# Prologue of a cross-attention kernel: the first keys written ahead of the queries, and batch 1's keys projected earlier

## The chip, the cores and the metric

One core of a Trainium2 chip runs the whole kernel. The metric is the device time of one execution in microseconds (us), here the median of three runs. TensorE multiplies matrices, VectorE and GpSimd do elementwise work and reductions, ScalarE does activations and copies, and SyncE issues every DMA of this kernel. The engines wait for one another on semaphores.

## The reference

32 batches of 64 queries attend to 1601 context rows each (16 heads of 8 values), then comes a small self attention and an expert layer. The change lies in the first part:

```python
x = x + _L0_xattn_ref(_layernorm(x, axis=-1), ctx_1024, ctx_1024, mask, Wq, bq, Wk, bk, Wv, bv, Wo, bo)

def _L0_xattn_ref(query, key, value, mask, Wq, bq, Wk, bk, Wv, bv, Wo, bo):
    q = _split_heads(query @ Wq.T + bq)
    k = _split_heads(key @ Wk.T + bk)
    v = _split_heads(value @ Wv.T + bv)
    scores = jnp.einsum('bhqd,bhkd->bhqk', q, k) / math.sqrt(DH)
    scores = jnp.where(mask[:, None, :, :], scores, jnp.float32(1e-09))
    attn = jax.nn.softmax(scores, axis=-1)
    x = jnp.einsum('bhqk,bhkd->bhqd', attn, v)
    return x.transpose(0, 2, 1, 3).reshape(B, -1, H * DH) @ Wo.T + bo
```

## The kernel before

The product of queries and keys is made in bf16, but at the precision of float32: every query and key is split into three bf16 parts, and six combinations of parts are laid side by side on the partitions ("slots"). Since a slot sits on other partitions than the projection's output, parts go through a scratch in HBM and come back: queries through `q_scr`, keys through `k_scr`.

**The loop.** A list of positions (`pos` from `FIRST` = -26) sets for each engine what it does at each one. There are 13 tiles of keys a batch. At each position TensorE makes the scores of one tile (L811), the values product of the tile before (L828), one projection of a later batch (keys L771, values L778) and some steps of row maxima of the next batch (L793), which VectorE reduces (L643). A batch's maxima take 16 steps. Out of them VectorE's `split_m` (L652 to L664) makes three bf16 parts, TensorE turns them into rows (`m_rows`, L801), ScalarE copies them, and SyncE moves them into the queries; only then do that batch's scores begin. Batch 0's first score tile stands at position 0, its maxima at -17 to -6, its `m_rows` at -4, and behind it the maxima of batch 1.

**The prologue**, on which the change works, is written out by hand, engine by engine:

- `QueryPhase` normalises x and transposes and projects it in four groups of 512 queries (`tensor`, L211 and L217; ScalarE L188, L191). VectorE splits each group in four steps (L153 to L159) and checks a quarter of its half of the mask (`fmin`, L162); ScalarE sums its own (`sum_mask`, L200).
- The keys of batches 0 and 1 are projected on TensorE (`k_proj`), copied by ScalarE with the bias (`evac_k`, L576), and split by GpSimd in four chunks of four steps (`split_k`, L513 to L518) into `kparts`, of which there is one. `split_k` of batch 1 waits until `write_k(0)` has landed.
- `write_k` (L406) writes `kparts` to `k_scr`; `read_k` (L416) reads six slots back into a buffer `kst`. Reads are paced: from the third on, each waits until the one two before it has landed. `store_q` (L111) and `load_qc` (L392) are the same two ways for queries, once for the first 512 and once for the rest; the rest is loaded late in the loop.
- `check_mask` joins the mask's results (L170 to L175), `count_true` adds them up over the partitions (L224), and `read_flag` writes 1 or 0 to `flag_i` (L180). Every engine loads the flag and branches: a loop for a mask that is true everywhere, which is what runs, or another.
- GpSimd also fills two buffers `kst` with ones (L500), the second time behind the splits of batch 1 and the mask's results.

Of the kernel before, what the change touches and what calls it, by code (L numbers as in the profile page):

```python
# [14 lines left out]
P = 128  # L15
NB, SQ, SK, D = 32, 64, 1601, 128
# [16 lines left out]
NCH = 4  # L33
# [28 lines left out]
class QueryPhase:  # L62
# [137 lines left out]
        nc.scalar.activation(words.bitcast(BF16), words, ACT.Copy, accum_out=self.fsum[:, g:g + 1])\  # L200
            .then_inc(self.fsum_done, 1)

    def tensor(self, pe):
        nc, ps_t, ps_q, xn = self.nc, self.room["ps_t"], self.room["ps_q"], self.room["xn"]
        pe.wait_ge(self.w_in, 48)
        for g in range(4):
            pe.wait_ge(self.xn_done, 4 * g + 4)
            if g >= 2:
                pe.wait_ge(self.tr_evac, g - 1)
            for t in range(4 * g, 4 * g + 4):  # L210
                last = nc.tensor.transpose(ps_t[g % 2][:, (t % 4) * P:(t % 4 + 1) * P], xn[:, t * D:(t + 1) * D],  # L211
                                           self.keep["ident"][:, :])
            last.then_inc(self.tr_done, 1)
            pe.wait_ge(self.tr_evac, g + 1)
            if g >= 2:
                pe.wait_ge(self.q_evac, g - 1)
            nc.tensor.matmul(ps_q[g % 2], self.wq[:, :], self.room["xnT"][:, 512 * g:512 * g + 512],  # L217
                             start=True, stop=True).then_inc(self.q_done, 1)

    def count_true(self, pe):  # L220

# [52 lines left out]
def cross_attention(nc, keep, drams, w, late_in):  # L274
# [5 lines left out]
    q_scr, k_scr, ident, ident_b, att = (keep[n] for n in ("q_scr", "k_scr", "ident", "ident_b", "att"))  # L280
    with ExitStack() as ctx:
# [99 lines left out]
        def sync_program(sp):  # L381
            def load_ctx(b, buf):
                sp.dma_start(ctxT[buf][:, :], ctx_d[b, :, :]).then_inc(ctx_in[buf], 16)

            def load_qc(first):

                lo, hi = (0, 512) if first else (512, TOK)
                sp.wait_ge(query.q_stored[0 if first else 1], NSLOT * 16)
                sp.wait_ge(qc_zero, 1 if first else 2)
                for j in range(NSLOT):  # L390
                    src = q_scr[j, :, :, :, lo:hi].rearrange("a r p n -> (a r) p n")
                    sp.dma_start(qc[rows_of(j), :, lo:hi], src).then_inc(q_in, 16)  # L392
# [7 lines left out]
            def write_k(b, first):  # L400

                if not first:
                    for part in kst_in:
                        sp.wait_ge(part, b * 48)
                sp.wait_ge(k_split, b * 4 + 4)
                sp.dma_start(k_scr[:, :, :, :, 0:SK].rearrange("s a r p n -> (a r p) s n"),  # L406
                             kparts[:, :, 0:SK]).then_inc(k_scr_in, 16)

            def read_k(b, buf):

                sp.wait_ge(k_scr_in, b * 16 + 16)
                for j, part in enumerate(K_OF_SLOT):
                    if j >= 2:
                        sp.wait_ge(kst_in[j % 2], b * 48 + 16 * (j // 2))
                    src = k_scr[part, :, :, :, 0:SK].rearrange("a r p n -> (a r) p n")
                    sp.dma_start(kst[buf][rows_of(j), :, 0:SK], src).then_inc(kst_in[j % 2], 16)  # L416
# [17 lines left out]
            query.load_mask(sp)  # L434
            load_ctx(1, 1)
            load_ctx(2, 2)
            query.store_q(sp, True)
            load_qc(True)
            sp.wait_ge(ones_in[0], 1)
            write_k(0, True)  # L440
            read_k(0, 0)
            query.store_q(sp, False)
            with sp.If(query.all_true(sp)):
                write_k(1, False)
# [2 lines left out]
                for pos in range(FIRST, LAST):  # L447
# [4 lines left out]
                    for off, what in LOADS.items():  # L452
                        b = batch_at(pos, off)
# [112 lines left out]
        def scalar_program(act):  # L566
            def evac_k(b, j, first, bank=misc):

                lo, hi = CH[j]
                w = hi - lo  # L570
                act.wait_ge(k_done, b * 4 + (j + 1))
                if j == NKF:
                    act.wait_ge(k_split, b * 4 + 1)
                elif j == 0 and not first:
                    act.wait_ge(k_split, b * 4)
                nc.scalar.activation(kf[j % NKF][:, 0:w], bank[:, 0:w], ACT.Identity, bias=bk[:, 0:1])\  # L576
                    .then_inc(k_evac, 1)

            def evac_m(b, first):

                act.wait_ge(mrow_done, b + 1)
                if not first:
                    act.wait_ge(m_in, b * 16)
                nc.scalar.activation(mrows[:, :, :], misc[0:2 * M_PARTS, :].rearrange("m (p q) -> m p q", q=SQ),
                                     ACT.Copy).then_inc(mrow_evac, 1)

            act.wait_ge(two_done, 1)
            nc.scalar.activation(kst_flat[1][:, :].bitcast(F32), two_ones[:, 0:1].to_broadcast([P, NPAIR * SKP // 2]),
                                 ACT.Copy).then_inc(ones_in[1], 1)
            act.wait_ge(w_in, 48)  # L590
            for j in range(3):
                evac_k(0, j, True, k_banks[j])
            for g in range(4):
                query.scalar(act, g)
                if g == 0:
                    evac_k(0, 3, True, k_banks[3])
                query.sum_mask(act, g)
            for j in range(NCH):
                evac_k(1, j, False, k_banks[4 + j])
            with act.If(query.all_true(act)):  # L600
                def exponentials(tile):

                    if not 0 <= tile < TILES:
                        return
                    n = keys_of(tile % KT)
                    act.wait_ge(score_ready, tile + 1)
                    if tile >= NPR:
                        act.wait_ge(pv_done, tile - NPR + 1)
                    nc.scalar.activation(probs[tile % NPR][0:n, :],  # L609
                                         score[0:n, :, :].rearrange("k a c -> k (a c)"), ACT.Exp).then_inc(exp_done, 1)  # L610

                for pos in range(FIRST, LAST):
                    exponentials(pos)
                    item = misc_at(pos)
                    if item and item[0] == "k":
                        evac_k(item[1], item[2], False)
                    if item and item[0] == "m":
                        evac_m(item[1], item[1] == 0)
            with act.Else():
                def body(b, r, half, known):  # L620
                    for j in range(NCH if known not in (0, 1) else 0):
                        evac_k(b, j, False)
                    evac_m(b, known == 0)
                    for h in range(2):

                        act.wait_ge(fill_done, b * 2 + (h + 1))
                        nc.scalar.activation(fill[:, h * 512:h * 512 + 512], misc[:, :], ACT.Identity, bias=tiny[:, 0:1])\
                            .then_inc(fill_evac, 1)
                    for t in range(KT):
                        n = keys_of(t)  # L630
                        act.wait_ge(arg_done, b * (2 * KT) + (2 * t + 2))
                        if not (known == 0 and t == 0):
                            act.wait_ge(pv_done, b * KT + t)
                        nc.scalar.activation(probs[t % 2][0:n, :], arg[0:n, :], ACT.Exp).then_inc(exp_done, 1)

                batches(act, body)

        def vector_program(dve):
# [57 lines left out]
            nc.vector.memset(tiny[:, :], 1e-9).then_inc(cst, 1)  # L696
            query.vector(dve)
            query.check_mask(dve)
            dve.wait_ge(query.q_stored[0], NSLOT * 16)
            for p in range(2):  # L700
                last = nc.vector.memset(v[p][:, :, :, ONE_COL], 1.0)
            last.then_inc(cst, 1)
            for g in range(2):
                evac_v(0, g, 0, None)
            query.read_flag(dve)
            with dve.If(query.all_true(dve)):
                for pos in range(FIRST, LAST):
                    b = batch_at(pos, SPLIT_M)
# [57 lines left out]
        def tensor_program(pe):  # L766
# [7 lines left out]
            def v_proj(b, g, buf):  # L774
                t0, t1 = VG[g]
                for t in range(t0, t1):
                    n = keys_of(t)
                    last = nc.tensor.matmul(misc[0:n, (t - t0) * P:(t - t0 + 1) * P],  # L778
                                            ctxT[buf][:, t * P:t * P + n], wv[:, :], start=True, stop=True)
                last.then_inc(v_done, 1)  # L780
# [58 lines left out]
            pe.wait_ge(w_in, 48)  # L839
            for j in range(NCH):  # L840
                k_proj(0, 0, j, 0, k_banks[j])
            query.tensor(pe)
            pe.wait_ge(k_evac, 4)
            v_proj(0, 0, 0)
            evacuated(pe, "v", 0, 0)
            v_proj(0, 1, 0)
            pe.wait_ge(query.q_evac, 4)
            for j in range(NCH):
                k_proj(1, 0, j, 1, k_banks[4 + j])
            query.count_true(pe)  # L850
            pe.wait_ge(k_evac, 8)
            with pe.If(query.all_true(pe)):
                def maxima(pos):
# [721 lines left out]
```

## Time and profile before

| | |
|---|---|
| median of three runs | 1239.58 us (1237.41 to 1240.21) |
| profiled execution | 1242.4 us, its span 1240.5 us |
| busy over the span | TensorE 1103.1 us, VectorE 812.8, ScalarE 642.8, GpSimd 525.6 |
| last score, values and maxima work of the loop | about the 27th of 40 slices of the span |
| mean granted clock of TensorE | 0.947 of full speed |

The profiled execution is one; its times are read against its own span. "Idle before, released by" names what ended a wait. Issue of a DMA on SyncE is shown as SPq; the landing is later. TensorE's busy share is high because its instructions overlap, and is no measure of its peak.

### The profile page before, as it was taken

Reading aid. Unit: us, or ns where it says so; the run is one execution under the profiler, and the core shown is the slowest. Engines: PE = TensorE matmul, PEld = TensorE weight load, DVE = VectorE, ACT = ScalarE, POOL = GpSimd, SP = SyncE. Lnnn points to the kernel's source line nnn. Section 1 sums busy time; section 2 is a strip of 40 time slices with the busy share of each in tenths; the row PEclk is TensorE's granted clock in tenths of the full one; section 3 lists DMA queues with packets and bytes.
Section 4 is the critical chain, followed back from the end, with each engine's and each line's share of the span. In section 5 each row is a group of like instructions: output and inputs, shape, how many; then the busy total and the mean of one; then the engine's idle time right before and its main releaser. Section 6 shows DMA issues by size and latency. Waiting matters only on the chain. (4 is left out here: it accounts for less than half of the span.)

```text
span 1240.5 us, 41434 instructions
## 1 busy us (share of the span) xinstructions
PE 1103.1 (89%) x18314; PEld 704.5 (57%) x18314; DVE 812.8 (66%) x1435; ACT 642.8 (52%) x774; POOL 525.6 (42%) x630
## 2 busy tenths in 40 slices
PE   4379899999999999999999999998684699999997
PEld 2235455555555555555655555555453567777775
DVE  7577687777878787878787878786179851111115
ACT  5126466666656666666666666655543133333331
POOL 8485455455544455445545554550177220000001
PEclk8669899999999999999999999999887879999999
DMA  6765856555655665565556655550000000000001
GB/s 241 232 210 177 226 181 202 188 176 178 198 188 158 191 197 156 187 196 184 171 190 190 196 164 188 175 165 13 21 18 0 1 1 17 18 17 17 17 17 34
DMA packets 62865, 164.24 MB, mean 132 GB/s; under 512 B 7904, under 2 KB 18784, under 8 KB 62560
## 3 DMA queue, kind: packets, MB, share of 16 engines
q1 hardware_dynamic: 62688, 161.64, 41.4%
q8 instruction: 141, 2.31, 0.8%
q14 instruction: 36, 0.29, 0.1%
HBM read 117.88 MB, written 43.54 MB: 130 GB/s over the span
## 5 line engine op out<-in xcount | busy, mean ns | idle before, releaser
L609 ACT ACTIVATE probs<-score 128x1024 f32<-128x1024 f32 (+1 forms) x416 | 425.7, 1023 | 251.9 <-PE score L811 249.5
L643 DVE TENSOR_REDUCE mx<-maxps 128x2 f32<-128x802 f32 (+1 forms) x512 | 485.7, 986 | 97.2 <-PE maxps L793 93.2
L828 PE MATMUL pvps<-probs,v 128*17 128x128 f32 x6656 | 265.7, 277 | 1.7 <-issue 1.0
L513 POOL CAST kparts<-kf 128x400 bf16<-128x400 f32 (+1 forms) x128 | 66.6, 521 | 348.9 <-ACT kf L576 309.7
L811 PEld LDWEIGHTS score<-qc,kst 64*128 64x128 bf16 x6656 | 123.6, 96 | 140.4 <-ACT probs L609 83.4
L811 PE MATMUL score<-qc,kst 64*128 64x64 bf16 x6656 | 172.2, 192 | 32.4 <-ACT probs L609 26.9
L793 PE MATMUL maxps<-kst,qc 64*64 64x401 bf16 (+1 forms) x2048 | 162.8, 356 | 19.8 <-DMA kst<-k_scr 12.9
L828 PEld LDWEIGHTS pvps<-probs,v 128*17 128x17 f32 x6656 | 147.2, 97 | 23.9 <-issue 2.4
L1446 DVE SCALAR_TENSOR_TENSOR acc<-ps_dn,swe,acc 128x128 f32<-128x128 f32 x128 | 36.0, 344 | 171.9 <-PE ps_dn L1484 154.3
L1380 ACT ACTIVATE hT<-ps_up 128x512 f32<-128x512 f32 x128 | 76.0, 598 | 139.2 <-PE ps_up L1495 139.0
L778 PE MATMUL misc<-wv,ctxT 128*128 128x128 f32 (+1 forms) x832 | 131.4, 299 | 10.5 <-DVE v L673 10.3
L1484 PEld LDWEIGHTS ps_dn<-wdn,hT 128*128 128x128 f32 x1024 | 119.2, 192 | 14.8 <-issue 14.8
L771 PE MATMUL misc<-ctxT,wk 128*128 128x400 f32 x242 | 118.2, 571 | 10.5 <-DMA ctxT<-in_ctxT 10.5
L778 PEld LDWEIGHTS misc<-wv,ctxT 128*128 128x128 f32 (+1 forms) x832 | 105.0, 196 | 39.6 <-issue 21.5
L673 DVE COPY v<-misc 128x512 f32<-128x512 f32 (+1 forms) x128 | 75.5, 590 | 76.6 <-PE misc L778 76.5
L518 POOL TENSOR_TENSOR kparts<-krest,kparts 128x400 bf16<-128x400 f32 (+1 forms) x128 | 119.8, 936 | 10.0
L515 POOL TENSOR_TENSOR krest<-kf,kparts 128x400 f32<-128x400 f32 (+1 forms) x128 | 119.4, 933 | 10.3
L793 PEld LDWEIGHTS maxps<-kst,qc 64*64 64x64 bf16 x2048 | 48.1, 105 | 132.1 <-issue 67.2
L516 POOL TENSOR_TENSOR kparts<-kf,kparts 128x400 bf16<-128x400 f32 (+1 forms) x128 | 120.4, 940 | 0.0
L1495 PE MATMUL ps_up<-xn3T,wup 128*128 128x512 f32 x256 | 118.3, 606 | 1.2 <-PEq L971 0.9
L1484 PE MATMUL ps_dn<-wdn,hT 128*128 128x128 f32 x1024 | 119.3, 275 | 0.0
L576 ACT ACTIVATE kf<-misc,bk 128x400 f32<-128x400 f32 x121 | 72.0, 595 | 79.3 <-PE misc L771 79.3
(171 smaller groups left out, 703.3 us busy)
## 6 DMA issues: line engine op xcount, KB each, us to landing
kst<-k_scr SPq DMA_DIRECT2D x192, 400.2 KB, 4.2
k_scr<-kparts SPq DMA_DIRECT2D x32, 1200.8 KB, 5.1
ctxT<-in_ctxT SPq DMA_DIRECT2D x32, 800.5 KB, 6.8
kst<-in_mask SPq DMA_DIRECT2D x1, 3202.0 KB, 12.5
q_scr<-qc SPq DMA_DIRECT2D x6, 384.0 KB, 5.8
qc<-q_scr SPq DMA_DIRECT2D x6, 384.0 KB, 7.5
wup<-in_w_up SPq DMA_DIRECT2D x8, 256.0 KB, 2.7
wdn<-in_w_dn SPq DMA_DIRECT2D x8, 256.0 KB, 3.0
```

The lines of the kernel that those rows point to most:

```text
L515: nc.gpsimd.tensor_tensor(krest[:, 0:w], f, part(HI), ALU.subtract).then_inc(k_chain, 1)
L516: nc.gpsimd.tensor_tensor(part(MID), f, part(HI), ALU.subtract).then_inc(k_chain, 1)
L518: nc.gpsimd.tensor_tensor(part(LO), krest[:, 0:w], part(MID), ALU.subtract).then_inc(k_split, 1)
L609: nc.scalar.activation(probs[tile % NPR][0:n, :], score[0:n, :, :].rearrange("k a c -> k (a c)"), ACT.Exp).then_inc(exp_done, 1)
L643: nc.vector.tensor_reduce(mx2[:, chunk, 2 * quad:2 * quad + 2], maxps[s % 2][:, :, 0:MCH[chunk][1]], AX.X, ALU.max).then_inc(max_red, 1)
L771: nc.tensor.matmul(bank[:, 0:hi - lo], wk[:, :], ctxT[buf][:, lo:hi], start=True, stop=True)\
L778: last = nc.tensor.matmul(misc[0:n, (t - t0) * P:(t - t0 + 1) * P], ctxT[buf][:, t * P:t * P + n], wv[:, :], start=True, stop=True)
L793: last = nc.tensor.matmul(maxps[s % 2][64 * side:64 * side + 64, a, 0:w], queries[rows, pair, :], kst[buf][rows, pair, lo:lo + w], start=T ...
L811: last = nc.tensor.matmul(score[0:n, a, pair * SQ:(pair + 1) * SQ], kst[buf][rows, pair, t * P:t * P + n], queries[rows, pair, :], start=T ...
L828: last = nc.tensor.matmul(pvps[32 * g:32 * g + VW, r * P:(r + 1) * P], v[p][0:n, t, pair, :], moving[:, pair, :, :], start=(t == 0 and r = ...
L1484: last = nc.tensor.matmul(ps_dn[tb % 2][:, j * P:(j + 1) * P], hT[tb % 2][:, c, j * P:(j + 1) * P], wdn[p][:, c, :], start=(c == 0), stop= ...
L1495: nc.tensor.matmul(ps_up[c][:, :], wup[p][:, c * P:(c + 1) * P], xn3T[:, 512 * tb:512 * tb + 512], start=True, stop=True).then_inc(up_done, 1)
```

## The change

Four edits, all in the prologue:

1. SyncE issues `write_k(0)` ahead of the first query stores, and `read_k(0)` ahead of the first query loads.
2. The six reads of batch 0 are not paced.
3. Batch 1's keys are projected between query groups 2 and 3 (two of four chunks) and behind group 3 (the others), where they stood behind two groups of value projections. ScalarE's copies follow.
4. The mask's count stands between the two value projections and no longer behind batch 1's keys, and VectorE writes the flag ahead of two memsets and two value copies.

```diff
-    def tensor(self, pe):
+    def tensor(self, pe, g):
...
@@ read_k
                 for j, part in enumerate(K_OF_SLOT):
-                    if j >= 2:
+                    if j >= 2 and not (isinstance(b, int) and b == 0):
                         sp.wait_ge(kst_in[j % 2], b * 48 + 16 * (j // 2))
@@ sync_program
             load_ctx(2, 2)
+            write_k(0, True)
             query.store_q(sp, True)
+            sp.wait_ge(ones_in[0], 1)
+            read_k(0, 0)
             load_qc(True)
-            sp.wait_ge(ones_in[0], 1)
-            write_k(0, True)
-            read_k(0, 0)
             query.store_q(sp, False)
@@ scalar_program
                 query.sum_mask(act, g)
-            for j in range(NCH):
+                if g == 2:
+                    for j in range(2):
+                        evac_k(1, j, False, k_banks[4 + j])
+            for j in range(2, NCH):
                 evac_k(1, j, False, k_banks[4 + j])
@@ vector_program
             query.check_mask(dve)
+            query.read_flag(dve)
             dve.wait_ge(query.q_stored[0], NSLOT * 16)
             for p in range(2):
                 last = nc.vector.memset(v[p][:, :, :, ONE_COL], 1.0)
             last.then_inc(cst, 1)
             for g in range(2):
                 evac_v(0, g, 0, None)
-            query.read_flag(dve)
@@ tensor_program
-            query.tensor(pe)
-            pe.wait_ge(k_evac, 4)
+            for g in range(4):
+                query.tensor(pe, g)
+                if g == 2:
+                    pe.wait_ge(k_evac, 4)
+                    for j in range(2):
+                        k_proj(1, 0, j, 1, k_banks[4 + j])
+            pe.wait_ge(query.q_evac, 4)
+            for j in range(2, NCH):
+                k_proj(1, 0, j, 1, k_banks[4 + j])
             v_proj(0, 0, 0)
+            query.count_true(pe)
             evacuated(pe, "v", 0, 0)
             v_proj(0, 1, 0)
-            pe.wait_ge(query.q_evac, 4)
-            for j in range(NCH):
-                k_proj(1, 0, j, 1, k_banks[4 + j])
-            query.count_true(pe)
             pe.wait_ge(k_evac, 8)
```

How the rows of TensorE stand in the prologue before, from the second query group on (`ctxT0`, `ctxT1` are the contexts of batches 0 and 1, so `ctxT1,wk` is a key projection of batch 1; L224 is the count):

```order
L211 MATMUL maxps0<-ident,probs 128x128 x4
L217 MATMUL maxps1<-v,wq 128x512
L211 MATMUL maxps0<-ident,probs 128x128 x4
L217 MATMUL maxps1<-v,wq 128x512
L778 MATMUL misc<-wv,ctxT0 128x128 x8
L771 MATMUL pvps<-ctxT1,wk 128x400
L771 MATMUL score<-ctxT1,wk 128x400
L771 MATMUL maxps1<-ctxT1,wk 128x401
L771 MATMUL maxps1<-ctxT1,wk 128x400
L224 MATMUL score<-ones_f,ok 1x1
L229 TENSOR_LOAD flag_i
```

And after; line numbers shift by a few:

```order
L211 MATMUL maxps0<-ident,probs 128x128 x4
L217 MATMUL maxps1<-v,wq 128x512
L774 MATMUL pvps<-ctxT1,wk 128x400
L774 MATMUL score<-ctxT1,wk 128x400
L211 MATMUL maxps0<-ident,probs 128x128 x4
L217 MATMUL maxps1<-v,wq 128x512
L774 MATMUL maxps1<-ctxT1,wk 128x401
L774 MATMUL maxps1<-ctxT1,wk 128x400
L781 MATMUL misc<-wv,ctxT0 128x128 x4
L224 MATMUL score<-ones_f,ok 1x1
L781 MATMUL misc<-wv,ctxT0 128x128 x4
L229 TENSOR_LOAD flag_i
```

The key projections of batch 1 moved ahead of the last query group and of the value projections, and the count moved between the two of these (the eight value matmuls stand apart now).

SyncE's queue at the same place, what was added and removed:

```order
 L383 DMA ctxT2<-in_ctxT 128x1601
+L406 DMA k_scr<-kparts 128x3x1601
 L111 DMA q_scr<-v 128x512 x6
+L416 DMA kst0<-k_scr 16x8x1601 x6
 L392 DMA qc<-q_scr 16x8x512 x6
-L406 DMA k_scr<-kparts 128x3x1601
-L416 DMA kst0<-k_scr 16x8x1601 x6
 L111 DMA q_scr<-qc 128x1536 x6
 L229 TENSOR_LOAD flag_i
```

The write of batch 0's keys passes the six query stores, and its six reads pass the six query loads.

VectorE's rows behind the mask's check:

```order
 L175 TENSOR_REDUCE ok<-ok_b 128x1
-L701 MEMSET v 128x104 x2
-L673 COPY v<-misc 128x32x16 x2
 L180 TENSOR_SCALAR flag_i<-score 1x1
+L705 MEMSET v 128x104 x2
+L676 COPY v<-misc 128x32x16 x2
 L229 TENSOR_LOAD flag_i
```

The flag passes the two memsets and the two value copies.

## Rows read from the trace of the kernel before

**Rows 1.** The page's tenths of busy time in 40 slices, TensorE's row

```profile
PE   4379899999999999999999999998684699999997
```

**Rows 2.** Timeline of TensorE: start, length, engine, line, idle before it

```profile
32.34 1.91 PE L778 MATMUL misc<-wv,ctxT 128*128 128x128 f32 x8
...
43.80 2.07 PE L778 MATMUL misc<-wv,ctxT 128*128 128x128 f32 x8 [9.55 <-DVE v L673]
...
48.93 0.19 PE L224 MATMUL score<-ones_f,ok 128*1 128x1 f32 x2
57.48 0.88 PE L793 MATMUL maxps<-kst,qc 64*64 64x400 bf16 x8 [8.35 <-DMA kst<-k_scr]
```

**Rows 3.** Timeline of SyncE's DMA issues: start, time to issue all

```profile
36.91 0.53 SPq L406 DMA_DIRECT2D k_scr<-kparts  x1
42.46 9.98 SPq L416 DMA_DIRECT2D kst<-k_scr  x6
52.49 5.64 SPq L111 DMA_DIRECT2D q_scr<-qc  x6
61.39 0.38 SPq L406 DMA_DIRECT2D k_scr<-kparts  x1
67.73 9.98 SPq L416 DMA_DIRECT2D kst<-k_scr  x6
```

**Rows 4.** Timeline of VectorE: query groups 0 and 1, mask's check, flag

```profile
24.23 0.74 DVE L153 CAST v<-att 128x512 bf16<-128x512 f32 x1
...
27.34 1.26 DVE L159 TENSOR_TENSOR v<-rest,v 128x512 bf16<-128x512 f32 x1
...
30.26 0.41 DVE L153 CAST qc<-att 128x512 bf16<-128x512 f32 x1
...
31.89 0.69 DVE L159 TENSOR_TENSOR qc<-rest,qc 128x512 bf16<-128x512 f32 x1
...
42.30 0.17 DVE L170 TENSOR_SCALAR ok_a<-fmin 128x4 f32<-128x4 f32 x1
...
42.90 0.14 DVE L701 MEMSET v<- 128x104 f32 x1
43.08 0.67 DVE L673 COPY v<-misc 128x512 f32<-128x512 f32 x1
...
49.16 0.14 DVE L180 TENSOR_SCALAR flag_i<-score 1x1 int32<-1x1 f32 x1 [2.56 <-PE score L224]
```

**Rows 5.** Timeline of GpSimd: splits of batches 0 and 1, the fill

```profile
27.11 0.95 POOL L518 TENSOR_TENSOR kparts<-krest,kparts 128x400 bf16<-128x400 f32 x1
47.75 0.52 POOL L513 CAST kparts<-kf 128x400 bf16<-128x400 f32 x1 [19.69 <-ACT kf L576]
...
61.24 5.54 POOL L500 MEMSET kst<- 128x6528 f32 x1
67.72 0.52 POOL L513 CAST kparts<-kf 128x400 bf16<-128x400 f32 x1 [0.94 <-DMA k_scr<-kparts]
```

**Rows 6.** Timeline of TensorE at the end of batch 0's maxima

```profile
82.17 0.58 PE L801 MATMUL misc<-ident_b,mparts 128*6 128x128 bf16 x4 [2.97 <-DVE mparts L664]
83.85 0.88 PE L793 MATMUL maxps<-kst,qc 64*64 64x400 bf16 x8 [1.09 <-DMA kst<-k_scr]
...
88.71 0.41 PE L811 MATMUL score<-qc,kst 64*128 64x64 bf16 x16
```

**Rows 7.** DMA issues of the key reads, and their stretch (DMA share, GB/s last)

```profile
kst<-k_scr SPq DMA_DIRECT2D x192, 400.2 KB, 4.2
...
44.00:53.00 9.00, 5.12 (x18) 3.38 (x18) 0.84 (x2) 2.38 (x4) 5.01 (x7) 0.85 0.74 205
```

**Rows 8.** Timeline of VectorE: a small step beside GpSimd's split

```profile
79.99 0.61 DVE L657 TENSOR_SCALAR mparts<-mx 128x8 bf16<-128x8 f32 x1
```

**Rows 9.** Timeline behind the loop: GpSimd's memset and VectorE beside it

```profile
895.91 6.93 POOL L1022 MEMSET vv<- 128x8192 f32 x1
...
897.99 1.10 DVE L1111 TENSOR_TENSOR wsum<-w_w,ident 128x128 f32<-128x128 f32 x5 [5.05 <-DVEq L281]
```

## What I predict, blind

> **What bounds the kernel now.** I read the page's busy tenths first [rows 1]: 40 slices of 31 us. From the sixth to the 26th slice TensorE stands at 9: there the loop over tiles goes at TensorE's pace. In the first three slices it stands at 4, 3 and 7. The change touches nothing of the loop, so it can only decide when the loop starts. The loop has no tie to absolute time, so what is gained before it comes off the end.
>
> Next, the timeline of TensorE around the start [rows 2]. The first maxima of batch 0 (L793) begin at 57.48 us after 8.35 us idle, put down to the key reads. The flag that lets TensorE into the loop had been written by 49.30 us (the last of rows 4: 49.16 + 0.14).
>
> Then SyncE's queue, to see why keys are late [rows 3]. The split of the keys of batch 0 was done at 28.06 us (27.11 + 0.95) [rows 5], but `write_k(0)` is issued only at 36.91 us, behind query stores and query loads. Reads start at 42.46 us, 5.55 us after the write's issue; the six are issued over 9.98 us and TensorE goes on at 57.48, 15.0 us after the first issue.
>
> Last, what follows the start [rows 6]: the row maxima of batch 0 reach `m_rows` at 82.17 us, 24.69 us after the first of them; TensorE then waits 1.09 us for keys of batch 1 (83.85), and the first score tile comes at 88.71, 31.23 us after the first maxima.
>
> **The key write and the reads.** `write_k(0)` now goes out when its split ends, at about 28.1 us, before the query stores. With the 5.55 us of [rows 3] it has landed at about 33.6. The reads carry 2.4 MB, six of 400.2 KB [rows 7]. Unpaced, their time is not in this trace. Bound from below: the paced stretch moved 205 GB/s at a DMA share of 0.74 [rows 7], so 277 GB/s if the share filled up, 8.7 us. From above: paced pace, 15.0 us. I take about 10, since a queue that never runs empty is nearer the full share: keys at 44, and the query loads behind them (768 KB, 2.8 us at the same rate) at 47; at the paced pace it would be 51.4. So the DMA side is ready between 45 and 51.4, most likely 47.
>
> **Keys of batch 1.** Their projections leave the place behind the value projections. The first two stand between query groups 2 and 3, the rest after group 3. They delay query group 3 on TensorE by two projections: four of them took 3.1 us (45.87 to 48.93, [rows 2]), so two take 1.5, or 3.1 if the clock were at half throughout. VectorE wants that group only at 38.3 us: a group and its part of the mask take 4.01 us, a third of 42.30 − 30.26 [rows 4], and two of them follow 30.26. Before, TensorE was through with its last query group when it began the value projections, at 32.3 us; 3.1 us later is still ahead of 38.3, so it is hidden. If the cover were gone it would cost at most those 3.1 us. GpSimd then splits batch 1's keys as soon as `kparts` is free, at 33.6 instead of 47.75 [rows 5]. The sixteen steps took 13.5 us there (47.75 to the memset at 61.24), so they end at 47.2, not 61.2. ScalarE's two earlier copies sit in a stretch in which it waits for TensorE.
>
> **What VectorE pays.** This is the term that decides the sum. GpSimd's split now runs from 33.6 to 47.2, over the query groups 2 and 3 of VectorE and the check of the mask. What that does is seen at group 0, which had GpSimd's split beside it: its four split steps took from 24.23 to 28.60 us, 4.37 us. Group 1, with GpSimd idle, took from 30.26 to 32.58, 2.32 us [rows 4]. So 2.05 us more for each of two groups, 4.1. The small steps of the check, 0.17 us alone (42.30), can be held as at 79.99, where a step over 8 values lasts 0.61 us [rows 8], with GpSimd's split beside it; I take 0.7 for the three together. The check, done by 42.90, is done at 47.7.
>
> By the Trainium skill, "SBUF — State Buffer", section Who interferes with whom, VectorE and GpSimd take one pair of SBUF ports as an exclusive lock, and the second to ask blocks for a whole instruction. This rule speaks against the move; the rows agree (0.61 against 0.17 us). Without it the check would end at 42.9. The same section leaves `tensor_reduce` out of the lock, so by it the mask's reductions keep their length.
>
> From the check: 0.45 us for the count and the flag (48.93 to 49.30 with the handover) gives 48.1. Behind the flag come the two memsets and the first value copy, 0.85 us (42.90 to 43.75): 49.0. This is what moving the flag read ahead of them costs, against saving every engine's wait for it. The second value projection takes 2.1 us [rows 2]: 51.1. TensorE then loads the flag into a register and branches; this is hidden now. Bounds: nothing, if it runs under the matmuls; 0.94 us from GpSimd, which starts its next work that long after its memset [rows 5]. I take 0.6 in the middle. The maxima of batch 0 start at 51.7 instead of 57.48: **5.8 us gained**.
>
> **What follows.** `m_rows` comes 24.7 us after the start, at 76.4. Keys of batch 1: the query stores, whose data are ready at 44.7 (30.26 + 4.01, + 4.01 + 2.05, + 4.37), take 5.64 us to issue [rows 3], so `write_k(1)` goes at about 50.2 (split done 47.2, flag 48.1). Write to first read took 6.34 us (61.39 to 67.73), first read to maxima 16.1 (67.73 to 83.85): ready at 72.7, 3.7 us ahead of need. So the wait of 1.09 us goes too. This read stays paced and pays its full time, under the maxima of batch 0. The sum is 5.8 + 1.1 = **6.9 us**.
>
> The profiled execution took 1242.4 us, 1.9 more than its span of 1240.5; it would become 1235.5. It lies 2.8 us above the median of the three runs, 1239.58, so the predicted median is 1239.6 − 6.9 = 1232.7.
>
> **Rivals.**
> (A) VectorE is not slowed. Then DMA sets the start at 47, and the gain is 10.5 + 1.1 = 11.6: 1228.0. For it: only two groups overlap, and GpSimd's split may start later than I place it. Against it: four steps of the same kind at the same sizes were slowed. The keys of batch 1 would be ready at about 70 against a need at 71.7, so they don't take it back.
> (B) The unpaced reads are no faster than paced, or hinder each other. At 51.4 they still tie with VectorE's chain; 3 us later, the gain is 4: 1235.6. For it: share and rate swing inside the read stretch.
> (C) The early flag read puts VectorE's memset of `v` under GpSimd's memset of `kst` (5.54 us, [rows 5]), which starts at 47.2. If GpSimd's write locks it out, the value copy comes after 52.7 and the start is at 56.5: gain 1.0 + 1.1 = 2.1: 1237.5, no change that can be told. Against it: from 895.91 to 902.84 a memset of GpSimd ran, and five two-input steps of VectorE in it took 1.10 us together, 0.22 each [rows 9]. By the same page and section of the Trainium skill only VectorE's two-port modes and its two-input steps against a reading GpSimd contend; the memset is neither, and the trace of before has no such pair.
> (D) Slower. Six reads in flight, with six loads behind, fall so far in rate that keys and queries of batch 0 are ready only after 58.6 us, 25 us after the first issue. Then the start is later than now by more than the 1.1 us that batch 1 gives back. It decides from 3.17 MB in 25 us, 127 GB/s; at 64 us it costs 5.4 us: 1245. Against it: the paced stretch with its gaps held 205 GB/s.
>
> **How the numbers follow.** Chances: my forecast (gain 5 to 8.5 us, 1231 to 1234.6) 0.57; A 0.18; B 0.12; C 0.08; D 0.05. A difference of 0.2% (2.5 us) is about what a measurement of this kernel can tell from none. Faster by more: forecast, A and B, 0.87; within it, C with the weak tail of B, 0.08; slower 0.05. The range goes from A at 1227.5 to the edge of C at 1237.0; it leaves out D, most of C and what would lie beyond A.
>
> **What the changed profile would show.** Right: `k_scr<-kparts` at about 28.1 us, the first key read at about 33.6; GpSimd's batch 1 casts from about 33.6; the split steps of query groups 2 and 3 at 4.3 us a group; the check ending near 47.7; the first maxima near 51.7 after a wait that is VectorE's and no DMA's; `m_rows` 24.7 us later, without a wait for keys behind it; the loop unchanged. Wrong: split steps at 2.3 us a group (A), first maxima released by a DMA (B, D), a VectorE memset of several us (C), or an interval from first maxima to first score that is not near 30.1 us, the present 31.23 less 1.1.

## The result, and the profile after

The changed kernel takes 1232.44 us (median of 8 runs, 1228.31 to 1235.07), the kernel before 1239.80 in the same comparison (8 runs). By the medians that is 7.4 us faster. The ratio of the comparison is 0.9936, 95% interval 0.9911 to 0.9961, so the gain lies between 4.8 and 11 us. I had said 1232.7, 6.9 us faster.

The profiled execution has a span of 1228.9 us, 11.6 less than the one before. That is more than the change brings, as will be seen. The head of the page and TensorE's tenths:

```profile
span 1228.9 us, 41434 instructions
...
PE   4489899999999999999999999988674699999997
```

The loop still stands at 9, as in [rows 1] (there up to the 27th slice, here up to the 26th); what changed lies in the first three slices. The timeline of TensorE (start, length, idle before, released by), which answers to [rows 2] and [rows 6]:

```profile
35.31 1.05 PE L781 MATMUL misc<-wv,ctxT 128*128 128x128 f32 x8
47.50 0.19 PE L224 MATMUL score<-ones_f,ok 128*1 128x1 f32 x2 [11.14 <-DVE ok L175]
48.82 2.07 PE L781 MATMUL misc<-wv,ctxT 128*128 128x128 f32 x8 [1.13 <-DVE v L676]
50.82 0.88 PE L796 MATMUL maxps<-kst,qc 64*64 64x400 bf16 x8
...
75.51 0.38 PE L804 MATMUL misc<-ident_b,mparts 128*6 128x128 bf16 x4 [3.16 <-DVE mparts L667]
75.82 0.76 PE L796 MATMUL maxps<-kst,qc 64*64 64x400 bf16 x8
...
80.62 0.41 PE L814 MATMUL score<-qc,kst 64*128 64x64 bf16 x16
```

The first maxima begin at 50.82 us, 6.66 sooner, right behind the value projection and with no wait for a DMA. `m_rows` follows 24.69 us later, to the hundredth as before. The wait of 1.09 us for batch 1's keys is gone. The first score tile comes at 80.62 instead of 88.71: 8.09 us.

SyncE's issues, as in [rows 3]:

```profile
28.09 0.38 SPq L406 DMA_DIRECT2D k_scr<-kparts  x1
28.64 4.65 SPq L111 DMA_DIRECT2D q_scr<-v  x6
33.40 3.89 SPq L416 DMA_DIRECT2D kst<-k_scr  x6
37.39 3.82 SPq L392 DMA_DIRECT2D qc<-q_scr  x6
44.17 2.94 SPq L111 DMA_DIRECT2D q_scr<-qc  x6
48.62 0.39 SPq L406 DMA_DIRECT2D k_scr<-kparts  x1
57.85 10.37 SPq L416 DMA_DIRECT2D kst<-k_scr  x6
```

The view of the query loads' line, with the time from issue to landing:

```profile
L392 SPq DMA_DIRECT2D qc<-q_scr x6: 584/598/632, 37.4 to 40.6; - x6
...
DMA to landing us min/median/max: 8.6/8.8/9.2
```

The first of the six query loads took the 9.2 us. The last is issued at 40.6 us and lands 8.6 us later, at 49.2. So the DMA side was ready 1.6 us ahead of TensorE. VectorE's timeline, as in [rows 4]:

```profile
34.23 1.10 DVE L153 CAST qc<-att 128x512 bf16<-128x512 f32 x1
...
37.38 1.31 DVE L159 TENSOR_TENSOR qc<-rest,qc 128x512 bf16<-128x512 f32 x1
...
40.34 0.45 DVE L153 CAST qc<-att 128x512 bf16<-128x512 f32 x1
...
42.83 1.31 DVE L159 TENSOR_TENSOR qc<-rest,qc 128x512 bf16<-128x512 f32 x1
...
45.90 0.51 DVE L170 TENSOR_SCALAR ok_a<-fmin 128x4 f32<-128x4 f32 x1
46.44 0.81 DVE L172 SCALAR_TENSOR_TENSOR ok_b<-fsum,ok_a 128x4 f32<-128x4 f32 x1
```

And GpSimd's, as in [rows 5]:

```profile
32.61 0.52 POOL L513 CAST kparts<-kf 128x400 bf16<-128x400 f32 x1 [4.55 <-DMA k_scr<-kparts]
...
38.10 1.39 POOL L516 TENSOR_TENSOR kparts<-kf,kparts 128x400 bf16<-128x400 f32 x1
...
48.15 5.54 POOL L500 MEMSET kst<- 128x6528 f32 x1
```

Query groups 2 and 3 took 4.46 (34.23 to 38.69) and 3.80 us (40.34 to 44.14) for the four split steps, against 2.32 with GpSimd idle.

### The profile page after: what moved, and what is told of

Read it like the earlier page. It is cut to its first block and busy times, and to the rows that moved or that the text cites. A ratio compares the mean times of both kernels' runs of the same rounds, so it can differ in the third digit from the quotient of the medians.

```text
span 1228.9 us, 41434 instructions
## 1 busy us (share of the span) xinstructions
PE 1098.1 (89%) x18314; PEld 701.6 (57%) x18314; DVE 817.4 (67%) x1435; ACT 642.6 (52%) x774; POOL 527.7 (43%) x630
```

## The experiments

The marks that I compare are read from the profiles: the first maxima, the first score tile, and the length of a batch in the loop, from one copy of `oT` (L680 before, L683 after) to the next. Undisturbed, this is 24.82 us in every kernel here, up to the last few batches. I count as the third batch's the length that ends behind the first score tile of the third batch, where the wait for its row maxima falls. Ratios are to the kernel before, run beside each on the same chip, with 95% intervals. Medians of different sets don't compare: the kernel before stood at 1240.99 us beside the first four of these runs, at 1236.54 beside the two with the flag last and the queries spread, and at 1237.58 beside the last two.

### SyncE's part alone

The kernel before with these lines:

```diff
...
+            write_k(0, True)
             query.store_q(sp, True)
-            load_qc(True)
             sp.wait_ge(ones_in[0], 1)
-            write_k(0, True)
             read_k(0, 0)
+            load_qc(True)
```

and the unpaced reads of batch 0.

> Only SyncE's part of the change: batch 0's keys written and read first, unpaced; the other engines in the order of before. My theory (two chains, the start of batch 0's maxima and the keys of batch 1, and both must move): the maxima start at about 50 us, since the flag is written at 49.3 as before, but the keys of batch 1 come no earlier (split from 47.8 to 61.2, write, 6 us, reads, 16 us: about 82.4), so TensorE waits some 8 us for them behind m_rows and the first score tile stands at about 87 us, against 88.7 before and 80.6 in the changed kernel. Time within 2 us of before. Rival (the start alone decides): first score tile at about 81 us, time as the changed kernel's, 7 us under before.

Measured: ratio 0.9997 (0.9968 to 1.0025). TensorE's timeline:

```profile
53.16 0.88 PE L793 MATMUL maxps<-kst,qc 64*64 64x400 bf16 x8 [2.89 <-ACT kf L576]
...
79.03 0.38 PE L801 MATMUL misc<-ident_b,mparts 128*6 128x128 bf16 x4 [3.16 <-DVE mparts L664]
81.26 0.88 PE L793 MATMUL maxps<-kst,qc 64*64 64x400 bf16 x8 [1.84 <-DMA kst<-k_scr]
...
86.31 0.61 PE L811 MATMUL score<-qc,kst 64*128 64x64 bf16 x16
```

The maxima start 4.3 us sooner than before, yet the first score tile gains only 2.4: part is given back as a wait for batch 1's keys. My start of 50 us was wrong. I had left out that TensorE waits for ScalarE's fourth key copy, which waits for GpSimd's first chunk; it ended at 52.2, and the flag's load behind it took 0.95 us. Both theories' numbers for the start missed; the wait for batch 1's keys was 1.84 us and not 8. The first score tile (87 expected, 81 by the rival) speaks for two chains. The time can't be told from the kernel before.

### The other engines' part alone

The changed kernel with SyncE's order and pacing of before.

> Only the other engines' part: batch 1's projections between the query groups and the early flag, with SyncE's order and pacing as before. My theory: the first maxima still wait for batch 0's keys until about 57.4 us, the wait behind m_rows goes, first score tile at about 87.2 us, time 1 to 2 us under before. Rival (the early projections and the early flag bring most of it): first score tile at 84 us or sooner, 4 us or more under before.

Measured: ratio 0.9979 (0.9953 to 1.0005). The timeline:

```profile
14.03 8.13 DVE L145 TENSOR_SCALAR probs<-x_sb,mv,rstd 128x128 f32<-128x128 f32 x12 [1.51 <-POOL rstd L127]
...
54.61 0.88 PE L796 MATMUL maxps<-kst,qc 64*64 64x400 bf16 x8 [8.57 <-DMA kst<-k_scr]
...
84.68 0.41 PE L814 MATMUL score<-qc,kst 64*128 64x64 bf16 x16
```

The first row is VectorE's, the others are TensorE's. The start waits for the keys as before and nothing waits for batch 1's. Both marks are 2.5 to 2.8 us earlier than expected. The timeline points to a reason outside the edit, which I did not test: in this execution the context landed late, the first key projection began at 12.24 us instead of 10.53, GpSimd's split of batch 0 began at 14.67 instead of 13.93, and VectorE, less held up by it, did its twelve normalising steps in 8.13 us instead of 10.30. In the nine other profiles GpSimd began within 0.11 us of these twelve steps, and they took 10.28 to 10.33 us. The first query group ended 2.33 us sooner, and all SyncE issues moved with it (36.91 to 34.57 for the key write). Less that shift the first score tile is at 87.0, as expected. So at this mark the parts alone give 2.4 and 1.7 us, and together 8.1: each alone runs into the other's chain. The times agree as far as they go: neither part's median can be told from the kernel before, by its interval.

### Batch 0's reads paced again

> The changed kernel with the six reads of batch 0 paced again. My theory (VectorE's chain sets the start, DMA is ready about 1 us ahead of it): paced reads are issued until about 43.5 us, the query loads land at 50 to 51.5, the maxima start between 50.8 and 51.8 us, the first score tile between 80.6 and 81.6, time within 1 us of the changed kernel. Rival (unpaced reads are what brought the start forward): start at 54 us or later, time 3 us or more above the changed kernel.

Measured: ratio 0.9964 (0.9940 to 0.9987). TensorE's timeline:

```profile
50.85 0.88 PE L796 MATMUL maxps<-kst,qc 64*64 64x400 bf16 x8
...
80.88 0.61 PE L814 MATMUL score<-qc,kst 64*128 64x64 bf16 x16
```

SyncE's issues of the key reads and the query loads:

```profile
33.41 10.54 SPq L416 DMA_DIRECT2D kst<-k_scr  x6
44.05 3.79 SPq L392 DMA_DIRECT2D qc<-q_scr  x6
```

The start is the same to 0.03 us and the first score tile within 0.3, as the theory had it. But the transfers did not end at the same time: the last key read, issued at 43.4, landed 4.9 us later, at 48.3, and the last query load at 50.6 (47.2 + 3.4). In the changed kernel these are 46.7 (36.7 + 10.0) and 49.2. Unpacing thus brings the DMA side forward by about 1.5 us, and TensorE sees none of it, since VectorE's chain ends later in both. With paced reads the two chains all but tie. The median lies 0.28% higher against before than the changed kernel's, with overlapping intervals. The profile has a wait of 6.49 us in the third batch, of a kind treated below, where the changed kernel waited 4.20. Whether it is tied to the pacing I did not test.

### GpSimd's split moved off VectorE's work

```diff
...
             for b in range(2):
+                if b == 1:
+                    pool.wait_ge(query.fmin_done, 4)
                 for j in range(NCH):
```

> The changed kernel, but GpSimd begins batch 1's split only when VectorE has reduced its part of the mask, so the two do not overlap. If VectorE was held by GpSimd's steps: its split steps of query groups 2 and 3 fall from 4.5 us a group back to 2.3, the mask's check ends at 42.9 us instead of 47.45. If it was held by something else: they stay above 4 us. The start can then gain only 1 us, to about 49.9, because the query loads land at about 49.8. The split ends at about 56 instead of 48.2, keys of batch 1 are ready at about 77 against a need at 75, so the first score tile comes at about 81.8 us, 1.2 us later than in the changed kernel. Rival (the lock is a net loss, avoiding it pays): first score tile at 79.7 us or sooner.

Measured: ratio 0.9945 (0.9920 to 0.9969). VectorE's timeline, the first and the last of the four steps of group 2:

```profile
34.25 0.42 DVE L153 CAST qc<-att 128x512 bf16<-128x512 f32 x1
...
35.89 0.69 DVE L159 TENSOR_TENSOR qc<-rest,qc 128x512 bf16<-128x512 f32 x1
```

TensorE's:

```profile
50.16 0.88 PE L798 MATMUL maxps<-kst,qc 64*64 64x400 bf16 x8 [3.64 <-DMA qc<-q_scr]
...
76.40 0.88 PE L798 MATMUL maxps<-kst,qc 64*64 64x400 bf16 x8 [2.27 <-DMA kst<-k_scr]
...
81.44 0.61 PE L816 MATMUL score<-qc,kst 64*128 64x64 bf16 x16
```

And GpSimd's split of batch 1 from its first step to the memset behind it:

```profile
42.35 0.52 POOL L513 CAST kparts<-kf 128x400 bf16<-128x400 f32 x1 [14.28 <-DVE fmin L162]
...
55.82 5.54 POOL L500 MEMSET kst<- 128x6528 f32 x1
```

VectorE's split steps fall back to 2.33 us a group and the check is done by 43.1. GpSimd's overlap was what held VectorE. The reverse shows too: GpSimd's sixteen steps take 13.47 us here, as in the kernel before, and took 15.5 in the changed kernel. The 4.4 us so won are not to be had: the start moves 0.66 us, to where the query loads land, and batch 1's keys, later by the shifted split, take back more. The first score tile is 0.8 us later, for the wait of 2.27 us shown above. This is the trade that edit 3 makes, measured from the other side.

### The flag behind the value copies again

> The changed kernel with the flag written behind the two memsets and the two value copies, as before. Theory: VectorE writes the flag at about 51.8 us, when the second value copy is done; TensorE must then load it, which took 0.95 us where it was exposed (in the run with SyncE's part alone), so the first maxima start at about 52.8 us instead of 50.8 and the first score tile at 82.6 instead of 80.6; time 2 us above the changed kernel. Rival (the flag's place does not matter, since SyncE and GpSimd are late anyway): first maxima within 0.5 us of 50.8.

Measured: ratio 0.9945 (0.9926 to 0.9964). The timeline of VectorE's flag and of TensorE:

```profile
51.16 0.14 DVE L180 TENSOR_SCALAR flag_i<-score 1x1 int32<-1x1 f32 x1
...
52.39 0.88 PE L796 MATMUL maxps<-kst,qc 64*64 64x400 bf16 x8 [1.87 <-issue]
...
82.65 0.61 PE L814 MATMUL score<-qc,kst 64*128 64x64 bf16 x16
```

The early flag is worth 1.6 us at the start and 2.0 at the first score tile. The rival falls. From flag to first maxima 1.1 us pass; with the flag early this runs under the value projection. The timing alone can't tell 2 us (0.16%): the intervals overlap.

### The loads in the loop

Both kernels have a larger wait that the change doesn't touch. In the third batch TensorE waits for the row maxima's move (6 KB), issued behind six query loads of 384 KB. First I spread these over positions 18 to 70:

> The changed kernel, with the six late query loads (384 KB each, one burst behind the key reads at position 14) spread over positions 18 to 70, one or two a batch. Both kernels show TensorE waiting 4.2 to 4.7 us in the third batch for the move of the row maxima, which lands 9 us after its issue behind that burst. Theory (the wait is the burst's): the wait falls below 1 us, the third batch takes 25 to 26 us instead of 28.9, the prologue is unchanged (first score tile at 80.6 us), and the median comes 3 to 4 us under the changed kernel's, near 1229 us. Rival (the wait is the key reads' and the context's, and the burst is not needed for it): the third batch stays above 28 us, time unchanged.

Measured: ratio 0.9937 (0.9914 to 0.9960), the changed kernel's own. Half right. The third batch fell from 28.93 to 25.66 us, but in the fifth a new wait came behind the 13 loads of later weights, with one of my query loads beside them, as TensorE's timeline shows:

```profile
183.90 0.60 PE L817 MATMUL score<-qc,kst 64*128 64x64 bf16 x16 [3.28 <-DMA qc<-mrows]
```

This wait moved and was not removed, and the gain of 3 to 4 us did not come.

Reading the clock by stretches showed that the wait has a second half. TensorE's timeline in the changed kernel has the wait:

```profile
133.42 0.41 PE L814 MATMUL score<-qc,kst 64*128 64x64 bf16 x16 [4.20 <-DMA qc<-mrows]
```

The busy time by stretches has the six us behind it. Its columns are the stretch and its length, the busy us of TensorE, its weight loads, VectorE, ScalarE and GpSimd, then the granted clock, the DMA share and GB/s:

```profile
134.00:140.00 6.00, 6.00 (x90) 2.74 (x82) 2.64 (x4) 2.87 (x4) 2.83 (x4) 0.50 0.51 159
```

The granted clock, 1.00 in the stretch before, is 0.50 (1.2 GHz) from 134 to 140 us, and the batch in which this falls takes 28.07 us instead of 24.82 with no wait for a DMA. With the queries spread, this batch is back at 24.81, and it is the one behind the new wait that takes 27.59, with the clock at 0.50 from 184 to 190 us. So the slower clock goes with the wait. The kernel before shows the same, 0.50 from 143 to 149 behind a wait of 4.67. So I spread the weight loads too, one a batch, in the changed kernel and in the kernel before:

```diff
...
-                    if pos == KT + 1:
-                        load_qc(False)
-                    if pos == 3 * KT + 1:
-                        load_late()
+                    if pos in LATE_Q:
+                        load_qc(False, LATE_Q[pos])
+                    if pos in LATE_W:
+                        load_late(LATE_WEIGHTS[LATE_W[pos]:LATE_W[pos] + 1])
```

> The changed kernel with both bursts of late loads spread: the six query loads as in the run before (positions 18 to 70) and the 13 loads of later weights one a batch from batch 7's position on. Theory (a wait of TensorE for the row maxima's move is paid twice, once as the wait and once by a granted clock of 0.88 in the batch behind it, 28.07 us against 24.82): no wait for the move over 1 us, no batch from the second to the tenth above 26.5 us except by short waits for key reads, and 4.2 + 3.25 = 7.4 us off the changed kernel: ratio to the kernel before near 0.988. Rival (only the wait is saved, or another transfer takes its place): 4 us or less, ratio 0.991 or more.

> The kernel before with the same spreading and nothing of the change. Theory (the prologue's gain and the loop's are independent): first score tile at 88.7 us as before, 4.7 + 2.5 = 7.2 us off the kernel before (ratio near 0.994), and the run with both lies a further 7 us below it, the change's own gain. Rival (the change's gain came from where the bursts fall, not from the start): the two spread kernels differ by less than 4 us.

Measured: 0.9910 (0.9889 to 0.9932) with the change, 1226.36 us, the lowest median and ratio here (its interval overlaps the changed kernel's); 0.9969 (0.9947 to 0.9990) without it, 1234.15 us. The change is worth 7.8 us on the spread kernel, as on the plain one: the start and the loop's loads are independent, and the rival of the second expectation falls. The spreading itself gives 3.2 to 3.8 us (0.26 and 0.31%), about half of what I expected, and clear of noise only without the change. By the numbers that I had set, the rival of the first expectation held: 4 us or less, another wait in the place of the one removed. The first score tile in TensorE's timeline with the change:

```profile
80.69 0.61 PE L818 MATMUL score<-qc,kst 64*128 64x64 bf16 x16
```

And without it:

```profile
87.53 0.61 PE L815 MATMUL score<-qc,kst 64*128 64x64 bf16 x16
```

Up to this mark the kernel without the change is the kernel before, where it stood at 88.71: without the change the mark scatters by at least 1.2 us between executions. The four profiles of the changed kernel's prologue, one of them with paced reads, have it between 80.62 and 80.88. The change brings 6.8 us at this mark in the spread pair, 8.1 in the plain one.

No wait for the maxima's move is left in either. But with the change TensorE's timeline has a wait of another kind in the same batch, for nothing that the profile names:

```profile
128.15 0.63 PE L835 MATMUL pvps<-probs,v 128*17 128x128 f32 x13 [1.90 <-issue]
```

Again the clock falls behind it, in the stretches' columns as above:

```profile
128.00:132.00 4.00, 3.85 (x53) 3.06 (x53) 0.69 (x1) 0.62 (x1) 0.00 (x0) 0.58 0.78 304
```

That batch takes 29.29 us, so my bound of 26.5 us was broken. The next takes 24.81: over the two, 2.9 us less than in the changed kernel (28.93 and 28.07), near what the medians show. The kernel without the change has one of 29.57 us, with a wait of 3.1 us for a key read in it. What holds TensorE's issue ahead of 128 us is open. So is whether other executions have it; only one of each kernel was profiled.

## Why the prediction was right

**The key write.** Issue at 28.1 and first read at 33.6 forecast, 28.09 and 33.40 measured.

**The reads.** Mis-sized. I had the keys landed at 44 and the DMA side ready at 47; the last key read landed at 46.7 and the last query load at 49.2, and in the run with the split moved TensorE waited for it until 50.16. I had filled the DMA share up at 277 GB/s. It did fill, but carried less, as the stretch from 34 to 45 us shows in the same columns:

```profile
34.00:45.00 11.00, 2.36 (x12) 1.58 (x12) 10.79 (x11) 2.40 (x4) 10.60 (x12) 0.70 0.98 239
```

At 239 GB/s the 3.17 MB of keys and queries take 13.3 us, to 46.7. The rest of the way to 49.2 falls where the second query stores, issued from 44.17, are in flight too; that these took it is argued, not tested. Paced reads took 14.9 us from first issue to last landing, unpaced ones 13.3, not 10. The error cost nothing, since VectorE's chain was later by 1.6 us.

**Query group 3.** The two key projections ahead of it put its transposes on TensorE at 30.20 us instead of 27.48, and VectorE took it at 40.34: hidden, as forecast.

**Batch 1's keys.** Three terms missed, in both directions: the split took 15.5 us, not 13.5 (32.61 to 48.15), since GpSimd is held by VectorE too (1.39 us for a step of 0.94); the query stores went out in 2.94 us, not 5.64, so `write_k(1)` came at 48.62 instead of 50.2; and from its issue to the first read 9.23 us passed, not 6.34, behind 2.3 MB of stores. The run with the split moved, where the sixteen steps took 13.47 us again, shows the first of these causes; the last is argued. The first read was at 57.85 against 56.5 forecast, and the keys stayed hidden, as forecast.

**VectorE.** The deciding term held. Groups at 4.46 and 3.80 us against 4.37 forecast, the check done at 47.45 (TensorE's count at 47.50) against 47.7. The check's two small steps took 0.51 and 0.81 us, and the whole check 1.55 us against 0.56 alone: 1.0 more, and not 0.7. That and the second group, which was held 1.48 us and not 2.05, miss in opposite directions, so the sum is nearer than its terms. The shift of GpSimd's split by the fourth run takes all of it away, so the cause is shown. The lock that the Trainium skill describes ("SBUF — State Buffer", Who interferes with whom) agrees in kind: the mask's reductions beside GpSimd took 1.80 and 1.81 us, as alone. GpSimd's share of the waiting shows that the price is paid on both sides.

**Flag, copy, projection.** Forecast 48.1, 49.0, 51.1; measured 47.88, 48.77, 50.89. The load of the flag, for which I took 0.6, cost nothing: it ran under the matmuls. My upper bound of 0.94 us was misread, too: [rows 5] put that wait of GpSimd down to the key write, and the first read of batch 1's keys was issued at 67.73 [rows 3], as GpSimd went on at 67.72, so both waited for its landing and not for the flag. The load costs 0.95 to 1.1 us where TensorE has nothing left to do, as two experiments showed. The start came at 50.82 instead of 51.7.

**What follows.** 24.69 us to `m_rows` and no wait: as forecast. First score tile 80.62, forecast 81.8 (51.7 + 30.1). The gain at that mark is 8.1 us against a sum of 6.9 (6.8 in the spread pair); the median moved 7.4. The path and the sum held. That the median came within 0.3 us of 1232.7 is in part luck: its interval is 6 us wide, and the load of the flag and the reads were mis-sized.

**The rivals.** The forecast case came true. A, VectorE not slowed, is excluded by its steps, and the fourth run shows that even then the start would be 50.16, not 47: A's price was too high. B was nearer than I gave it: unpacing brought the reads forward by 1.6 us and not 5, and DMA was ready only 1.6 us ahead. C: VectorE's memsets (47.92 to 48.25) were all but through when GpSimd's began at 48.15, so for them the case hardly arose; the value copies behind them ran beside it and took 0.66 and 0.69 us, against 0.67 and 0.69 before, so nothing locked them out. D: no sign.

**The profile's own span** fell by 11.6 us, 3.5 more than the first score tile. This lies in the loop, where between the third and the twelfth batch short waits and clock falls took more in the one execution before (27.89 us against 24.92 for the twelfth). I take it for scatter between executions; the median didn't follow it.

## What to carry to other kernels

Where two chains meet, list the marks on both before pricing an edit: here each half of the change alone gave about 2 us at the first score tile, and both gave 8. When work is moved beside another engine, look in the trace for one place where these two already overlap, and take the price from that row. When a transfer is small but awaited, look at what stands ahead of it in the queue; and look at the clock behind a wait as well as at the wait.

## What the runs showed of the hardware

- Behind each of TensorE's waits of 3.3 to 6.5 us for the maxima's move, one in each of eight profiles, the granted clock stood at 0.50 for some 3 to 7 us, after being at 1.00. In the changed kernel the batch with a wait of 4.2 us was 4.1 us longer than undisturbed ones, and the next 3.25. Spreading the query loads took both excesses out of these two batches (25.66 and 24.81 us) and put 2.9 and 2.8 us on two later ones.
- VectorE and GpSimd hold each other up on both sides: with the overlap VectorE's four steps took 1.6 to 1.9 times as long, and GpSimd's sixteen 15.5 us instead of 13.5.
- Small shifts may change how much they collide: in the one profile in which GpSimd began 0.7 us later, VectorE's twelve steps took 8.13 us, against 10.28 to 10.33 in the nine others. No run tested this by itself.
- Six reads in flight, with the query loads behind them, moved 239 GB/s at a DMA share of 0.98; two in flight, with gaps, 205 at 0.74 in the kernel before. From the first issue to the last landing the six took 13.3 us and 14.9 us paced in the same place, and TensorE's start was the same.
